# Order of the eight second matmuls of a shared expert and its gate-weighted bias

**Profiler page.** How to read it: one execution, slowest core, us unless ns; L and a number is a source line. 1 busy time by engine, 2 the same in 40 slices (tenths; PEclk the granted TensorE clock), 3 DMA queues, 4 the chain that set the end, 5 groups by cost and what they waited for, 6 DMA issues and landing times.

```text
span 205.8 us, 3960 instructions; the slowest of 8 cores (199.2 to 205.8 us)
## 1 busy us (share of the span) xinstructions
PE 189.6 (92%) x1449; PEld 146.1 (71%) x1449; DVE 138.5 (67%) x354; ACT 134.5 (65%) x298; POOL 104.0 (51%) x131
## 2 busy tenths in 40 slices
PE   7499887699999999999999699999999999999891
PEld 2378665468768788787897478978787777777560
DVE  0746779968777762777656756568746788679642
ACT  2358564939957863878686657788767774885210
POOL 7354700598899470130077747235150689895400
PEclk9969999969999999999999889999999999999999
DMA  4700999901103233611343133221003110110001
GB/s 125 251 38 1 292 277 327 297 29 41 38 16 101 77 107 98 209 76 54 102 128 107 51 110 97 77 102 29 26 0 130 28 35 19 50 29 0 0 5 51
DMA packets 9171, 18.68 MB, mean 91 GB/s; under 512 B 1728, under 2 KB 3680, under 8 KB 8896
## 3 DMA queue, kind: packets, MB, share of 16 engines
q1 hardware_dynamic: 7136, 14.93, 22.7%
q0 software_dynamic: 1296, 3.02, 5.3%
q10 hardware_dynamic: 720, 0.48, 0.7%
HBM read 11.87 MB, written 6.55 MB: 90 GB/s over the span
## 4 chain that ended last, share of the span: by engine, by line
PE 82%; DVE 11%; DMA 3%; ACT 2%; issue 1%; POOL 0%; DVEq 0%
PE ring L663 18%; PE o_ps L685 17%; PE scores L650 15%; PE ring L754 6%; PE ring L767 5%; PE ring L617 3%; PE ring L612 3%; DMA x_sb<-x 3%; PE ring L741 2%; PE ring L613 2%; DVE w_raw L1181 2%; DVE probs L1026 2%; PE ring L626 2%; PE ring L628 1%; PE ring L627 1%; DVE turned L1035 1%
## 5 line engine op out<-in xcount | busy, mean ns | idle before, releaser
L506 POOL TENSOR_SCALAR probs<-probs,row_inv 128x1024 f32<-128x1024 f32 (+3 forms) x64 | 50.2, 797 | 47.0 <-DVE row_inv L1031 46.5
L1026 DVE CUSTOM_DVE_ANT_0 probs<-scores,mask 128x1024 f32<-128x1024 f32 (+3 forms) x64 | 50.6, 818 | 16.9 <-PE scores L650 16.4
L885 ACT ACTIVATE probs<-probs,neg_max 128x1024 f32<-128x1024 f32 (+3 forms) x64 | 52.7, 824 | 9.5 <-DVE neg_max L1026 9.5
L663 PE MATMUL ring<-ident,probs 128*128 128x128 f32 x320 | 44.2, 281 | 1.7 <-ACT turned L855 1.6
L663 PEld LDWEIGHTS ring<-ident,probs 128*128 128x128 f32 x320 | 35.9, 142 | 10.1 <-issue 3.9
L685 PE MATMUL o_ps<-turned,v_all 128*64 128x256 f32 (+1 forms) x384 | 38.1, 348 | 0.0
L650 PE MATMUL scores<-k_parts,q_parts 64*128 64x512 f32 (+1 forms) x288 | 35.2, 377 | 2.6 <-DVE neg_max L1026 2.6
L855 ACT ACTIVATE turned<-ring 128x512 f32<-128x512 f32 x40 | 23.0, 596 | 18.8 <-PE ring L663 15.2
L1035 DVE COPY turned<-ring 128x512 f32<-128x512 f32 x40 | 26.7, 684 | 10.9 <-PE ring L663 10.9
L650 PEld LDWEIGHTS scores<-k_parts,q_parts 64*128 64x128 f32 x288 | 24.9, 189 | 11.8 <-issue 6.7
L685 PEld LDWEIGHTS o_ps<-turned,v_all 128*64 128x64 f32 x384 | 23.9, 137 | 9.6 <-issue 2.7
(11 more groups left out here) (152 smaller groups left out, 260.2 us busy)
## 6 DMA issues: line engine op xcount, KB each, us to landing
w_ring<-w SPq DMA_DIRECT2D x7, 514.0 KB, 7.8
tokens<-xs SPq DMA_DIRECT2D x10, 256.0 KB, 2.8
xs<-w_ring SPq DMA_DIRECT2D x2, 1024.0 KB, 10.2
ys<-xn SPq DMA_DIRECT2D x7, 256.0 KB, 3.4
ys<-third_result SPq DMA_DIRECT2D x3, 256.0 KB, 2.0
xs<-w_ring SPq DMA_DIRECT2D x1, 640.0 KB, 12.0
w_raw<-wv SPq DMA_DIRECT2D x2, 256.0 KB, 6.9
w_raw<-wm SPq DMA_DIRECT2D x1, 512.0 KB, 4.6
```

The source lines that it names most:

```text
L506: nc.gpsimd.tensor_scalar(at, at, row_inv[:, pair % 2, i:i + 1], 1.0, ALU.mult, ALU.mult).then_inc(scaled[s], 1)
L663: last = nc.tensor.transpose(bank(*key)[:, b * P:(b + 1) * P], probs_of(pair, s, h)[:, j * P:(j + 1) * P], ident[:, :])
L885: nc.scalar.activation(probs_of(pair, s, h), probs_of(pair, s, h), ACT.Exp, bias=neg_max[:, pair % 2, i:i + 1], scale=-1.0, accum_out=row_ ...
L1026: nc.vector.tensor_tensor_reduce(probs_of(pair, s, h), score_bank(s, h), mask[:, T - width:T], -1.0, -2 * NEG, ALU.add, ALU.min, neg_max[: ...
```

**Starting point.**

| what | value |
|---|---|
| median of the timed runs | 205.18 us |
| span of the profiled execution, slowest core (2) | 205.8 us |
| spans of all cores | 199.2 to 205.8 us |
| TensorE matmul busy | 189.6 us (92%), x1449 |
| TensorE weight load busy | 146.1 us (71%) |
| VectorE, ScalarE, GpSimd busy | 67%, 65%, 51% |
| TensorE's share of the chain that ended last | 82% |
| VectorE, DMA, ScalarE in that chain | 11%, 3%, 2% |
| granted TensorE clock, core 2 and core 4 | 0.975 and 0.997 |

**Task.**

```python
def ffn(x, ws1, bs1, ws2, bs2, We1, Be1, We2, Be2, Wr, br):      # E = 31, K = 3, INTER = DIM = 128
    shared = gelu(x @ ws1 + bs1) @ ws2 + bs2
    aff = softmax(x @ Wr + br)
    vals, idx = top_k(aff, K)
    gates = sum(one_hot(idx, E) * vals[..., None], axis=-2)
    routed = sum over e of gates[e] * (gelu(x @ We1[e] + Be1[e]) @ We2[e] + Be2[e])
    return shared + routed + x

x = x + attention(layernorm(x)) + ffn(layernorm(x), ...)         # x is 4 x 1024 x 128 f32, 16 heads
```

**Patch.** In the shared quad's `dn`, the four matmuls of the hidden values (128 rows of weights) run first, then the four of the gates (32 rows of weights). They were interleaved, one of each for each tile of 128 columns. The start flag is now set on the first of the eight only, the stop flag on the last only; each group of 128 columns still gets its two products summed in the same bank.

```diff
                 for slot in range(len(QUADS[q])):
                     cols = slice(slot * P, (slot + 1) * P)
                     last = nc.tensor.matmul(bank(*key)[:, cols], hidden(q)[:, cols], expert_w(q, slot)[:, INTER:INTER + C],
-                                            start=True, stop=q != SHARED)
-                    if q == SHARED:
-                        last = nc.tensor.matmul(bank(*key)[:, cols], gates_t[:, cols], b2_sb[:, :], start=False, stop=True)
+                                            start=q != SHARED or slot == 0, stop=q != SHARED)
+                if q == SHARED:
+                    for slot in range(len(QUADS[q])):
+                        cols = slice(slot * P, (slot + 1) * P)
+                        last = nc.tensor.matmul(bank(*key)[:, cols], gates_t[:, cols], b2_sb[:, :], start=False,
+                                                stop=slot == len(QUADS[q]) - 1)
                 last.then_inc(ring_full, 1)
```

**Forecast.** TensorE was taken to bound the kernel where the change acts. The sum was 6 x 0.195 = 1.2 us less on TensorE, all of it expected at the end: 204.0 us, with a range of 203.2 to 205.1.

**After the run.** About level: a run takes 0.49% less time than it did.

The changed kernel took 204.24 us (median of 13 runs, 203.52 to 205.03), the kernel before in the same series 205.47 us (204.37 to 206.35). The ratio is 0.9951, 95% interval 0.9931 to 0.9971: 1.0 us less, between 0.6 and 1.4.

A forecast was written before the change was run, and what follows sets the result against it.

The forecast's parts named there:

- The price of a change of height: Shared quad's second stage: each matmul following one of the other height pays about 0.195 us, its weight load not hiding.
- a second write to the same columns: Ruled out as the cost: both records of every f32 matmul write the same columns too, at the fast pace.
- Six changes fewer: Shared quad's second stage: height changes eight times before, twice after; 6 x 0.195 = 1.2 us less on TensorE.
- The rival that 32-row matmuls are slow among themselves: Four 32-row matmuls keep 0.41 us each; saving 3 x 0.195 = 0.6 us, time 204.6 us; no separate chance given.
- The rival that a wait or a drop of the clock moves to a worse place: Earlier work shifts a TensorE clock drop or probabilities wait, costing 1.2 and another 0.8 us: 206.0 us; no separate chance.
- The combine near the end: Near 186 us: its first four operations, 2.29 us, may wait for the last gather and keep the gain; should move along.
- All of 1.2 us at the end: What follows the block is nearly all led by TensorE, so the whole 1.2 us was expected at the end: 204.0 us.

The follow-up runs named there:

- the heights in pairs: Changed kernel's flags, the eight matmuls ordered two of 128 rows, two of 32, and again; 203.99, 205.09, 205.9 and 212.44 us, too few for a ratio; block 2.36 us.
- the columns in another order: Changed kernel's flags, heights alternating, each hidden-values matmul followed by a gates' matmul, meant for the next tile; 205.12 us, ratio 1.001 to the kernel before.

**Why the prediction was right.**

It gave 204.0 us with a range of 203.2 to 205.1 and a chance of 0.74 for faster by over 0.3%; measured were 204.24 us and a ratio of 0.9951 (0.9931 to 0.9971). It started from 205.18 us; in the series of the result the kernel before took 205.47, so of the 1.2 us forecast 1.0 came.

The main cause of the measured outcome is the number of times that TensorE goes from weights of 128 rows to weights of 32 rows or back. The kernel before did so eight times in the shared expert's second stage (seven times inside and once on leaving), the changed kernel does it twice, and each change costs 0.19 us, because the next weights start to load later: pairs of loads follow each other by 0.41 to 0.43 us at a change of height and by 0.22 or 0.23 without one, though the loads themselves last the same. The block of eight matmuls took 3.13 us before and 1.98 after, on every core. With the alternating order kept and the 32-row weights merely padded to 128 rows it took 1.79 us, which is eight matmuls at 0.22 us and leaves no room for a cost of the order itself.

Step by step:

- **The price of a change of height, 0.195 us, from 0.41 us for a matmul behind one of the other height against 0.22 us, read as a weight load that doesn't hide.** Right. Blocks with none, one, three and seven changes took 1.79, 1.98, 2.36 and 3.13 us.
- **That the cost isn't that of a second write to the same columns.** Right, and more than argued now: with the weights padded to one height, four matmuls still wrote the columns of the one ahead, and each took 0.22 us; with the heights in pairs none did, and each of the three changes still cost 0.19 us. With the heights alternating, the flags of the changed kernel and three such writes instead of four, the block took 3.13 us again and the ratio to the kernel before was 1.001 (0.9985 to 1.0035), so fewer start flags brought nothing.
- **Six changes fewer, 1.2 us less on TensorE.** Right: 1.15 us less in the block.
- **The rival that 32-row matmuls are slow among themselves (0.6 us saved).** Wrong: four of them took 1.08 us, of which 0.19 is the change ahead of them, so 0.22 us each, as those of 128 rows.
- **The rival that a wait or a drop of the clock moves to a worse place (206.0 us).** It didn't come true: one more wait of 0.9 us for turned probabilities appeared on the slowest core, and the kernel was still 1.0 us faster.
- **The combine near the end, the additions of the routed results on VectorE, could keep the gain, but should move along with the last gather.** It moved along: from the end of the block to the start of the combine it was 107.0 us before and 106.9 after, and the gather left earlier too. Its first four operations took 2.29 us before and 2.41 after, against 1.15 for the next four; what holds them was not tried.
- **All of 1.2 us at the end.** Perhaps somewhat too much: 1.0 us, between 0.6 and 1.4, so the full 1.15 us isn't excluded. The padded kernel, which saves 1.54 us on TensorE (the change on leaving goes too), gained 0.8 us (0.35 to 1.27) at the end by the ratio. Its cores 4 to 7 ended 1.42 us earlier (mean over the runs of their median), with a standard error of 0.13, so all of it may have arrived; cores 0 to 3, one of which was the slowest in every run, 1.16 us, with a standard error of 0.16. The granted clock of cores 0 to 3 was 0.992 before and 0.991 then, a difference of less than twice its error. A straight line through the spans of these cores against their granted clock (kernel before, padded, and the one with the columns in another order, with a level of its own for each core and each kernel) gives 0.09 us for a thousandth of clock and puts the padded kernel 1.43 us below the kernel before at equal clock, with a standard error of about 0.1; the same line for cores 4 to 7 gives 1.51 us. So at equal clock nearly the whole saving arrives on both halves of the chip. Why the clock was lower, if it was, stays open.

**What to carry to other kernels.**

When f32 matmuls with short weights (few rows) are mixed with full ones, count how often TensorE goes from one height to the other: here each time cost 0.19 us, almost the price of another 128x128 f32 matmul, and it shows in the chain as records of one kind at two paces. Group them by height, or pad the short ones to full height with rows that meet zeros, which cost no time on TensorE here and made the order free. To see whether such a gain reaches the end, compare block and rest separately, and on the same core: the span of the slowest core moved by 3.3 us here, of which 1.15 us was the change, and what lies behind the block differed on one and the same core by up to 1.6 us between the two traces.

**What the runs showed that was not expected.**

- A matmul with 32 rows of weights took exactly as long as one with 128 (0.22 us for f32, 128 columns), so padding was free: the padded block, with no change of height at all, was 0.19 us shorter than that of the changed kernel.
- The same 0.2 us stands elsewhere in the kernel: the `up` matmuls right behind the score matmuls, whose weights have 64 rows, took 1.09 us for eight records, and those right behind 128-row `dn` matmuls 0.89 us. That this is the same price is read from the traces and was not tried alone. The kernel before, from its chain (L650 scores, L754 `up`, L767 `dn`):

```profile
99.53 1.58 PE scores L650 x12
101.11 1.09 PE ring L754 x8
102.20 0.89 PE ring L767 x8
103.09 0.89 PE ring L754 x8
```
